# A convolution and attention kernel: an own order for the first sixty convolution steps

**Profiler page.** How to read it: one execution, slowest core, us unless ns; L and a number is a source line. 1 busy time by engine, 2 the same in 40 slices (tenths; PEclk the granted TensorE clock), 3 DMA queues, 4 the chain that set the end, 5 groups by cost and what they waited for, 6 DMA issues and landing times. The chain is left out here.

```text
span 401.0 us, 6503 instructions; the slowest of 8 cores (397.7 to 401.0 us)
## 1 busy us (share of the span) xinstructions
PE 351.2 (88%) x2414; PEld 255.4 (64%) x2414; DVE 270.8 (68%) x607; ACT 178.0 (44%) x306; POOL 131.8 (33%) x147
## 2 busy tenths in 40 slices
PE   5546889799999999999999988989998887998995
PEld 2546878697997897785776665555543576476222
DVE  4999965674974985865977967989940248664023
ACT  3343515154525435426436536555577505942001
POOL 0464575869663444231230121110201016800000
PEclk9876998999999999999999999999999998999999
DMA  7610110200000101000000004924910049919912
GB/s 194 179 33 2 34 34 0 83 2 2 0 2 0 29 2 26 2 0 29 1 2 26 2 0 152 314 87 150 332 70 1 2 138 299 332 42 330 318 48 105
DMA packets 8031, 34.09 MB, mean 85 GB/s; under 512 B 1344, under 2 KB 1984, under 8 KB 4800
## 3 DMA queue, kind: packets, MB, share of 16 engines
q1 hardware_dynamic: 8000, 33.68, 26.0%
HBM read 32.62 MB, written 1.05 MB: 84 GB/s over the span
## 5 line engine op out<-in xcount | busy, mean ns | idle before, releaser
L1139 ACT ACTIVATE ex<-ps 128x512 f32<-128x512 f32 (+1 forms) x136 | 75.0, 586 | 63.3 <-PE ps L799 47.5
L1359 DVE TENSOR_REDUCE mpart<-ps 128x1 f32<-128x512 f32 (+2 forms) x144 | 86.1, 637 | 17.2 <-PE ps L777 16.8
L703 PE MATMUL ps<-cp,w2s 128*128 128x256 f32 (+2 forms) x624 | 92.9, 285 | 3.6 <-DVE p L1317 2.1
L703 PEld LDWEIGHTS ps<-cp,w2s 128*128 128x128 f32 x624 | 83.8, 189 | 10.5 <-issue 5.1
L777 PE MATMUL ps<-kst,qst 128*128 128x512 f32 (+2 forms) x144 | 56.3, 407 | 0.4 <-ACT ex L1139 0.3
L799 PE MATMUL ps<-qm,kst 128*128 128x512 f32 (+2 forms) x144 | 53.3, 399 | 3.7 <-DVE qm L1390 2.9
L703 PE MATMUL ps<-xp,w1s 128*128 128x256 f32 (+1 forms) x252 | 41.2, 316 | 10.5 <-DVE xp L1295 8.1
L703 PEld LDWEIGHTS ps<-xp,w1s 128*128 128x128 f32 x252 | 36.8, 213 | 16.4 <-issue 9.6
L826 PE MATMUL ps<-ex,vs 128*17 128x512 f32 (+2 forms) x288 | 38.4, 562 | 3.5 <-ACT ex L1139 3.5
L799 PEld LDWEIGHTS ps<-qm,kst 128*128 128x128 f32 x144 | 26.4, 188 | 17.4 <-ACT ex L1139 8.5
L777 PEld LDWEIGHTS ps<-kst,qst 128*128 128x128 f32 x144 | 26.7, 188 | 16.1 <-ACT ex L1139 6.4
(11 more groups left out here) (198 smaller groups left out, 596.8 us busy)
## 6 DMA issues: line engine op xcount, KB each, us to landing
wa<-in_f SPq DMA_DIRECT2D x11, 1024.0 KB, 13.9
late<-in_f SPq DMA_DIRECT2D x6, 1024.0 KB, 15.0
xn<-in_x_nat SPq DMA_DIRECT2D x8, 256.0 KB, 3.2
zt<-in_f SPq DMA_DIRECT2D x2, 1024.0 KB, 7.8
T<-in_f SPq DMA_DIRECT2D x2, 1024.0 KB, 7.7
z<-in_f SPq DMA_DIRECT2D x2, 1024.0 KB, 11.0
xi<-in_x_cm SPq DMA_DIRECT2D x6, 320.0 KB, 3.1
T<-in_w SPq DMA_DIRECT2D x1, 1152.0 KB, 10.0
```

Of the source, the lines that this page charges most:

```text
L703: mm = pe.matmul(acc[:, a, dst, :], w[:, wi, dy, form, lo:lo + C], x[:, xi_, src, form, :], start=(m == wi == xi_ == 0), stop=(m >= HALF - ...
L1139: act.activation(ex[:, n % ESL, 0:w], ring(("exp", g, u))[:, 0:w], ACT.Exp).then_inc(e_out.sem, 1)
L1359: dve.tensor_reduce(mpart[:, g % 2, r, c:c + 1], ring(st)[:, 0:w], AX.X, ALU.max).then_inc(smax.sem, 1)
```

**Starting point.**

| | before |
|---|---|
| time, median of 3 runs | 404.66 us (403.19 to 410.34) |
| profiled execution, its time | 402.92 us |
| its span on the slowest core | 401.0 us (cores: 397.7 to 401.0) |
| TensorE products busy | 351.2 us, 88% |
| VectorE busy | 270.8 us, 68% |
| ScalarE busy | 178.0 us, 44% |
| GpSimd busy | 131.8 us, 33% |
| TensorE busy from 20 to 30 us, granted clock | 4.51 us of 10, 0.74 |
| VectorE busy from 20 to 30 us | 9.97 us of 10 |
| TensorE busy from 60 to 70 us, granted clock | 9.96 us of 10, 0.88 |

**Task.**

```python
c1 = conv3x3(elu(x), W1) + b1
a, b = split(conv3x3(c1, W2) + b2)
c3 = a * sigmoid(b)                      # q, k, v = c3 @ Wq, c3 @ Wk, c3 @ Wv (+ biases)
x = x + c3 + tile(causal_attention(q, k, v), 8) @ W3 + b3
t = tokens(x)
t = t + (ln(t) @ ln(t).T) @ ln(t)        # without a softmax
t = t + expert_choice_ffn(ln(t))         # softmax over tokens, top 8 tokens of each of 64 experts
```

**Modification.** The first sixty steps get a table of their own (FIRST), which says after which step each stage stands in the list; from step 60 on the old rules hold. VectorE makes the forms of W2 (before: GpSimd) and the forms of c1 of groups 0 and 1 (before: GpSimd). The low parts of W2 are made in halves of its output channels: those of c2b first, those of c2a after step 36. ScalarE and VectorE take up some of their stages at other places. TensorE gets 2 more products at its start, 12 before c1 of group 2 and 10 before c2b of group 0 whose results nobody reads. The two lines that register the stage names with VectorE and GpSimd are left out.

```diff
--- before.py
+++ after.py
@@ -94,7 +94,7 @@
 FOLD_STEP = 1
 LAG = 2
 X_BY_DVE = (0, 1, 2, 3)
-C_BY_DVE = (2,)
+C_BY_DVE = (0, 1, 2)
 
 HOLD = {"q": 2, "k": 2, "v": 0, "fold": 1, "mh0": 1, "mh1": 1, "ct": 0, "gram": 3, "zt": 0}
 
@@ -182,6 +182,28 @@
 FORMS_OF = {"own": (0, 3), "sum": (1, 2)}
 
 
+FIRST = {
+    5: [("copy_m", "c1", 0), ("add_m", "c1", 0), ("exp_x", 2), ("w2",)],
+    12: [("small",), ("pixels", "c1", 0), ("w2_forms", 1, 3), ("elu", 2), ("forms_x", 2), ("load", 4)],
+    17: [("copy_m", "c1", 1), ("add_m", "c1", 1), ("w2_sums",), ("high_x", 2)],
+    18: [("forms_c", 0), ("low_x", 2)],
+    24: [("pixels", "c1", 1), ("w2_low", 1, 0)],
+    25: [("high_c", 0), ("low_c", 0), ("exp_x", 3)],
+    26: [("forms_c", 1), ("w2_low", 1, 1)],
+    29: [("copy_m", "c1", 2), ("add_m", "c1", 2)],
+    30: [("high_c", 1), ("low_c", 1)],
+    36: [("pixels", "c1", 2), ("w2_low", 0, 0), ("w2_low", 0, 1)],
+    38: [("elu", 3), ("forms_x", 3)],
+    40: [("high_x", 3), ("forms_c", 2), ("low_x", 3)],
+    41: [("copy_m", "c2b", 0), ("add_m", "c2b", 0)],
+    45: [("high_c", 2), ("low_c", 2), ("exp_x", 4)],
+    48: [("pixels", "c2b", 0)],
+    50: [("tanh", 0)],
+    51: [("elu", 4), ("forms_x", 4)],
+    53: [("copy_m", "c2a", 0), ("add_m", "c2a", 0)],
+}
+
+
 def conv_steps():
 
 
@@ -192,16 +214,17 @@
         if g >= 0:
             runs += [("c2b", g, n) for n in range(CHUNKS)] + [("c2a", g, n) for n in range(CHUNKS)]
     out = [[("load", 0), ("load", 1), ("small_in",), ("exp_x", 0), ("exp_x", 1), ("w1_sums",), ("elu", 0),
-            ("forms_x", 0), ("w1_own",), ("w1_low",), ("high_x", 0), ("low_x", 0), ("load", 2), ("exp_x", 2),
-            ("w2",), ("elu", 1), ("forms_x", 1)]]
-    out += [[r] for r in runs]
+            ("forms_x", 0), ("w1_own",), ("w1_low",), ("high_x", 0), ("low_x", 0), ("load", 2), ("load", 3),
+            ("elu", 1), ("forms_x", 1), ("w2_forms", 0, 1), ("high_x", 1), ("low_x", 1)]]
+    out += [[r] + FIRST.get(n, []) for n, r in enumerate(runs)]
     for n, (k, g, part) in enumerate(runs):
         def later(d, *steps):
-            out[min(n + 1 + d, len(runs))] += steps
+            if n + d >= 5 * CHUNKS:
+                out[min(n + 1 + d, len(runs))] += steps
         if part == HALF - 1:
             later(COPY_LATER, ("copy_m", k, g), ("add_m", k, g))
         if part == CHUNKS - 1:
-            later(PIX_LATER, *([("small",)] if (k, g) == ("c1", 0) else []), ("pixels", k, g))
+            later(PIX_LATER, ("pixels", k, g))
             if k == "c1":
                 later(FC_LATER, ("forms_c", g))
                 later(HC_LATER if g != 1 else 8, ("high_c", g))
@@ -210,12 +233,6 @@
                 later(TANH_LATER, ("tanh", g))
             if k == "c2a":
                 later(GATE_LATER, ("gate", g))
-        if (k, g) == ("c1", 0):
-            if part == HALF:
-                later(2, ("elu", 2), ("high_x", 1), ("low_x", 1), ("w2_sums",))
-        if (k, g) == ("c1", 1):
-            if part == 1:
-                later(1, ("forms_x", 2), ("w2_low",), ("high_x", 2), ("low_x", 2))
         if k == "c1":
             if part == 0 and 0 < g < GROUPS - 2:
                 later(0, ("load", g + 2))
@@ -672,7 +689,7 @@
         def _(pe):
 
             pe.wait_ge(s_w1, 16)
-            for _ in range(WARM_START):
+            for _ in range(WARM_START + 2):
                 pe.matmul(ps[:, 7, :], c3[:, 0:128], c3[:, 0:GT], start=True, stop=True)
 
             pe.wait_ge(s_lo, 2)
@@ -686,6 +703,13 @@
 
                 for _ in range(n):
                     pe.matmul(ps[:, 5, 0:128], ident, con[:, K_ID:K_ID + 128], start=True, stop=True)
+
+            def fill(n):
+
+
+                pe.wait_ge(s_con, 16)
+                for _ in range(n):
+                    pe.matmul(ps[:, 7, 0:128], ident, con[:, K_ID:K_ID + 128], start=True, stop=True)
 
             def conv(k, g, n, w, lo, x, rows):
 
@@ -723,6 +747,8 @@
                     return [(slice(r0 + dy, r1 + dy), slice(r0, r1))]
 
                 if n == 0:
+                    if g == 2:
+                        fill(12)
                     pe.wait_ge(x_low.sem, x_low.at(g))
                 conv("c1", g, n, w1s, 0, x_forms(g), rows)
 
@@ -739,8 +765,11 @@
 
                 if n == 0 and half:
                     if g == 0:
+                        fill(10)
                         pe.wait_ge(s_lo, 4)
                     pe.wait_ge(c_low.sem, c_low.at(min(g + 1, GROUPS - 1)))
+                if n == g == half == 0:
+                    pe.wait_ge(s_lo, 6)
                 conv(k, g, n, w2s, half * C, cp, rows)
 
             def ring_bank(key):
@@ -1242,6 +1271,17 @@
             make_weights(dve, w1r, w1f, s_w1f)
 
 
+            def w2_forms(first, end):
+
+                dve.wait_ge(s_w2, 32)
+                for n in range(first, end):
+                    if n:
+                        dve.wait_ge(s_w2f, n)
+                    into, a, b, op = ((0, w2r[:, :, 0, :], w2r[:, :, 2, :], ALU.add),
+                                      (1, w2f[:, :, 0, :], w2r[:, :, 1, :], ALU.subtract),
+                                      (0, w2f[:, :, 0, :], w2r[:, :, 1, :], ALU.add))[n]
+                    dve.tensor_tensor(w2f[:, :, into, :], a, b, op).then_inc(s_w2f, 1)
+
             def w1_own():
 
                 dve.wait_ge(s_w1h, 1)
@@ -1251,12 +1291,15 @@
                 dve.wait_ge(s_w1h, 2)
                 low_sum(w1f, w1s)
 
-            def w2_low():
-
-                dve.wait_ge(s_w2h, 1)
-                low_own(w2r, w2s)
-                dve.wait_ge(s_w2h, 2)
-                low_sum(w2f, w2s)
+            def w2_low(half, sums):
+
+
+                cut = slice(C * half, C * half + C)
+                dve.wait_ge(s_w2h, 1 + sums)
+                if sums:
+                    low_sum(w2f[:, :, :, cut], w2s[:, :, :, :, cut])
+                else:
+                    low_own(w2r[:, :, :, cut], w2s[:, :, :, :, cut])
 
             def small():
 
@@ -1645,11 +1688,6 @@
                 ins = pool_e.memset(crow[:, :, col:col + 1], 0.0)
             ins.then_inc(s_setp, 1)
 
-            def w2_forms():
-
-                pool_e.wait_ge(s_w2, 32)
-                make_weights(pool_e, w2r, w2f, s_w2f)
-
             def ready():
 
                 pool_e.wait_ge(s_b, N_B)
```

More of the change, by code:

```diff
@@ L1472, in gate_scale @@
                 dve.tensor_scalar(sg, sg, 0.5, 0.5, ALU.mult, ALU.add).then_inc(gate_half.sem, 1)
-            stages = {"w1_own": w1_own, "w1_low": w1_low, "w2_low": w2_low, "small": small,
+            stages = {"w2_forms": w2_forms, "w1_own": w1_own, "w1_low": w1_low, "w2_low": w2_low, "small": small,
                       "ready": ready, "forms_c": forms_c, "tanh": gate_scale, "elu": elu, "forms_x": forms_x,
@@ L1704, in stats @@
                 rstd(g, mv1, ve1, rs1)
-            stages = {"ready": ready, "w2": w2_forms, "forms_x": forms_x, "add_m": add_m,
+            stages = {"ready": ready, "forms_x": forms_x, "add_m": add_m,
                       "forms_c": forms_c, "gate": gate, "foldq": bias, "stats": stats}
```

**Effect.** Slower: a run takes 0.62% more time than it did.

The changed kernel takes 406.21 us (median of 20 runs, 403.9 to 431.92) where the kernel before takes 403.72 us (median of 20 runs, 401.81 to 411.34). The ratio is 1.0062, 95% interval 1.004 to 1.0084: 2.5 us slower (0.0062 x 403.7). It is taken without the executions in a second, slower state, three of the changed kernel's 20 (411.84, 417.32 and 431.92 us). The profiled execution took 404.44 us, its span on the slowest core (core 3; before it was core 7) is 402.5 us against 401.0 us, and TensorE's products are busy for 355.9 us against 351.2 us, VectorE 266.5 us against 270.8 us, GpSimd 119.4 us against 131.8 us.

The account below looks back on a forecast made before the run. VectorE was taken to bound the kernel up to about 50 us; beyond, a -2 to +1.5 us shift of c1 of group 3's second half, with a little from a better clock, reaches the end: likeliest 402.5 us, range 397 to 407.

Parts of the forecast that it names:

- VectorE bounds the start: Up to about 50 us: VectorE busy without a gap, while TensorE waits 5.49 us for the inputs of c1 of group 1.
- taking GpSimd's work away frees it: VectorE up to 51 us: some 9 of 13 us of stretch go, some 6 us of work are added.
- about 21 forecast: TensorE's start of c1 of group 1: forecast at about 21 us, instead of 26.20.
- c2b of group 0 starts 7 us earlier, at 37.5: TensorE's start of c2b: less stretch, some 2 us of deferred W2 low parts and the new order bring it to about 37.5.
- little of the lead lasts: TensorE's next fixed point, the second half of c1 of group 3 at 56.67 us, is held by the pixels of c2a.
- elu of group 4 ends between 48 and 52 us: VectorE: elu behind about 2.5 us of work and a wait for tanh; before, it ended at 50.48.
- the second half of c1 of group 3 moves by -2 to +1.5 us: TensorE's fixed point at 56.67 us shifts with elu of group 4; this shift reaches the end.
- a better clock gives a little back: TensorE: a little from a better clock reaches the end together with the fixed point's shift; no size given.
- The named way to slower, 409 us: Stretch stays on VectorE, elu slips to 55 us, everything behind by 4.5 us; chance of slower 0.06.
- The likeliest time, 402.5 us: Whole kernel: no change by the 2% bound, range 397 to 407 us, chance 0.81 within 2%.

**Why the prediction was wrong: the chain came out later, and the longer wait cost clock.**

The main cause of the measured 2.5 us: in the new table elu of group 4 (on VectorE, the start of the input of c1 of that group) stands behind the pixels of c2b (VectorE's joining of the two halves of that run), and GpSimd, as before, makes the forms of group 4 from this elu ahead of the sums of c2a, for which TensorE waits. Elu ended at 53.22 us instead of 50.48, TensorE waited 2.78 us instead of 0.91 us for the second half of c1 of group 3, that half came 1.6 us later on the mean of the cores, and the clock behind the wait fell. With only these sums put ahead of these forms the changed kernel took 403.02 us, 0.9983 of the kernel before instead of 1.0062; with only elu and forms of group 4 moved back in the old order the kernel before took 407.08 us, 1.0086.

- That VectorE bounds the start and that taking GpSimd's work away frees it: right. The addition that took 2.29 us beside GpSimd took 0.83 us, c1 of group 1 started at 20.82 us (about 21 forecast). The Trainium skill, "SBUF — State Buffer", section "SBUF: two separate sides", says that VectorE operations with two SBUF inputs and GpSimd operations that read SBUF take a shared pair of ports in turn; the additions in the traces of the two kernels agree, 2.29 against 0.83 us, though no run here isolates the ports.
- That c2b of group 0 starts 7 us earlier, at 37.5: it started at 39.41, 5.4 us earlier. Too much by 2 us, and without consequence, for the reason of the next point.
- That little of the lead lasts up to the next point where TensorE is held, the second half of c1 of group 3: right, and even less lasted than forecast. The 2 us that deferring half of W2's low parts gave came back on VectorE ahead of elu and forms of group 3 (40.02 to 41.97 us), and by the low part of the input of group 3 VectorE was only 0.5 us ahead of the kernel before (46.29 against 46.78). The copy of c2b's first half on ScalarE stood behind the high part of that input (46.17 us), so c2a waited 2.99 us, and the pixels of c2b came only 0.3 us earlier.
- That elu of group 4 ends between 48 and 52 us, so that the second half of c1 of group 3 moves by -2 to +1.5 us: this is the first step that failed. Elu ended at 53.22, and the half moved by +1.55 between the slowest cores of the two profiles, just past the late end. The work ahead of the elu and the wait for tanh were named, but their sum came out too short: VectorE stood idle for 0.62 us in front of the pixels of c2b, whose sums hang on ScalarE's late copy, and for 0.70 us in front of the scaling of the gate, which waits for tanh. Without these two the elu would have ended at 51.90, inside the range (53.22 less 1.32). The chain behind it on GpSimd was 1.2 us shorter than before, while VectorE stood still beside it (4.02 against 5.21 us); without that the loss would have been larger.
- That a better clock gives a little back: the second step that failed, with the wrong sign. TensorE ran at a granted clock of 0.86 from 30 to 40 us where it had 0.77 before (means of the eight cores), but VectorE set the starts there, so this was worth nothing at the end. Behind the 2.78 us of idle time the granted clock lay at 0.72 to 0.80 on all eight cores from 57 to 63 us (1.00 on seven of eight before), which mixes the two levels of 1.2 and 2.4 GHz, and the stretch from the start of the half to its last nine products, with q and k between, took 4.4 us instead of 3.6. With ten products whose results nobody reads put into this wait the clock stayed at 1.00 and the ratio fell from 1.0062 to 1.0019. The Trainium skill, "TensorE: Matmul & The Clock Gate", section "What's actually happening", states two levels set by how busy TensorE was; the runs with products in the wait agree.
- The named way to slower, 409 us, by operations of VectorE that GpSimd's work beside them goes on stretching until the elu slips to 55 us: the right place and the wrong reason. The elu's own operations were not stretched (0.49 and 0.82 us); they stood behind others. The order was enough.

The likeliest time, 402.5 us, thus erred by 3.7 us: it was taken from the early side of a shift that came out at the late end, and it added clock where clock was lost. That 406.21 us still lies inside the stated 397 to 407 us, and the change inside 2%, is owed to the width of that range and not to the sum.

**What to carry to other kernels.**

A lead on the first engines is worth what arrives at the next point where all of them meet: follow each engine's list up to that point, for every semaphore on the way, before counting the lead. When stages of a list are put in a new order, look on the slower helper engine (here GpSimd) for work with a later use that stands ahead of work somebody waits for; one swap of such two moved the time here by 0.8% (1.0062 to 0.9983 of the kernel before). Work that is deferred gains nothing if the same engine must do it ahead of that point. A wait of TensorE can cost more than its length, since the clock behind it can fall; products whose results nobody reads, put into the wait, gave 0.4% here when they ended inside it (2.39 of 2.78 us), and nothing that the runs show when they ran over (4.63 us).

**What the runs showed of the hardware.**

In the same place, ahead of the second half of c1 of group 3, a wait of TensorE of 2.78 us was followed by a lowered granted clock on all eight cores, and one of 2.2 to 2.4 us (the kernel before with only elu of group 4 moved back) on six of eight; with waits of 0.9 us (the kernel before) it was lowered on one of eight. In the changed kernel without its added products the five cores that waited 2.06 to 2.77 us had the lowered clock, the three that waited 0.81 to 1.02 us did not. Ten 128x128 products in float32 stand as 20 in the trace and took 2.39 us at full clock, twenty took 4.63 us: twice what was counted on. GpSimd's sums took 0.72 us each while VectorE stood still, and 1.56 and 1.71 us beside VectorE's work at 47 us (both in the changed kernel), so that a stage's duration on GpSimd depends on where in the order it lands.
